# Attention scores from two float32r parts, two heads at a time in the array's row halves

### What is the reference?

```
xn  = layernorm(x)                      # x: (4, 1024, 256), float32
qkv = xn @ w_qkv.T + b_qkv              # 16 heads of 16
s   = softmax(causal(q @ k.T / 4)) @ v  # per head, 1024 x 1024
s   = s @ w_out.T + b_out
g   = silu(moe(xn))                     # 8 experts of 96, top 2, all computed
x   = x + s * g
```

### What does the change do?

Queries and keys are split into two float32r parts in place of three bfloat16 ones; three products of parts make one score. They take 48 rows and, with the shift, 50, so heads 0 and 1 of a quad lie in partitions 0 to 63 of the stack and heads 2 and 3 in partitions 64 to 127. A step now scores two heads (`side` 0 and 1), each into a bank of its own, with 512 columns. Nine such pieces, all full, take the place of the five tiles: 18 steps for a quad in place of 20. The value products take half a piece (256 columns) for four heads, four steps after the scores in place of six. GpSimd no longer computes a third part, ScalarE no second one, and masks are skipped in pieces without a diagonal. The second stack shares its memory with other tensors, so its first load (quad 1) is issued when all expert outputs are done, in the midst of quad 0. Exponentials can run ahead by 10 slots in place of 12.

```diff
-Q_PART = (0, 0, 1, 1, 0, 2)
-K_PART = (0, 1, 0, 1, 2, 0)
+Q_PART = (0, 0, 1)
+K_PART = (0, 1, 0)
-TILES = (((0, 0),), ((1, 0), (7, 896)), ((2, 0), (6, 768)), ((3, 0),), ((4, 0), (5, 512)))
-PV_LAG = QUAD + 2
+CHUNKS = (((0, 0, 512, 0),),
+          ((0, 512, 1024, 0),),
+          ((1, 512, 1024, 0),),
+          ((1, 128, 512, 0), (7, 896, 1024, 384)),
+          ((2, 512, 1024, 0),),
+          ((2, 256, 512, 0), (6, 768, 1024, 256)),
+          ((3, 512, 1024, 0),),
+          ((3, 384, 512, 0), (5, 640, 1024, 128)),
+          ((4, 512, 1024, 0),))
+STEPS = 2 * NCHUNK
+PV_LAG = 4
...
-            qk_parts = sb("qk_parts", [P, 3, QKF, S], BF16, region)
+            qk_parts = sb("qk_parts", [P, 2, QKF, S], F32R, region)
...
+                        if quad == 1:
+                            sp.wait_ge(down_ready, NT)
                         if quad >= 2:
-                            sp.wait_ge(score_ready, NTILE * QUAD * (quad - 1))
+                            sp.wait_ge(score_ready, STEPS * (quad - 1))
...
+                        for side in range(SIDES):
+                            from_ = slice(r + side * HALF // 2, r + (side + 1) * HALF // 2)
+                            for n in range(PAIRS):
+                                at = slice(side * HALF + n * HD, side * HALF + (n + 1) * HD)
+                                sp.dma_start(qs[at], qk[Q_PART[n]][from_, f, :].bitcast(F32)).then_inc(stack_loaded[i], 16)
+                                sp.dma_start(ks[at], qk[K_PART[n]][from_, f + 1, :].bitcast(F32)).then_inc(stack_loaded[i], 16)
...
                     def scores(n):
-                        for j, col in TILES[tile]:
...
+                        for j, q0, q1, col in CHUNKS[chunk]:
+                            for side in range(SIDES):
+                                at = slice(side * HALF, side * HALF + KROWS)
+                                last = nc.tensor.matmul(ps[:, 2 * (n % 2) + side, col:col + q1 - q0],
+                                                        ks[at, p, j * P:(j + 1) * P], qs[at, p, q0:q1],
                                                         start=True, stop=True)
...
                     def weigh_values(n):
...
-                        for j, q0, q1, c0 in pieces(TILES[tile])[piece]:
+                        for j, q0, q1, c0 in pieces(CHUNKS[chunk])[piece]:
                             for h in range(QUAD):
+                                side, p = divmod(h, 2)
                                 last = nc.tensor.matmul(ps[VW * h:VW * (h + 1), 4 + 2 * (quad % 2) + q0 // CH, q0 % CH:q0 % CH + q1 - q0],
                                                         values[:, j, quad * QUAD + h, :],
-                                                        prob_slot(g * QUAD + h)[:, c0:c0 + q1 - q0],
+                                                        prob_slot(2 * g + p)[:, side, c0:c0 + q1 - q0],
...
-                                nc.scalar.activation(prob_slot(n)[:, 0:w], pair[:, 0:w], ACT.Exp).then_inc(exp_done, 1)
-                    act.wait_ge(pv_done, NTILE * NQ - 1)
+                            nc.scalar.activation(prob_slot(n), ps[:, 2 * (n % 2):2 * (n % 2) + 2, :], ACT.Exp).then_inc(exp_done, 1)
+                    act.wait_ge(pv_done, NCHUNK * NQ - 3)
```

More of the change, by code:

```diff
@@ L52 @@
 KROWS = SROWS + 2
+HALF = P // 2
+SIDES = 2
+LOADS = 2 * PAIRS * SIDES + 2 * SIDES
 ROUTE_AT = 4
@@ L57 @@
 OUTPUTS_AFTER = {1: (2, 3), 2: (4,), 3: (5,)}
+OUT_TANH_AT = 4
 NORM_BANK = (6, 7, 6)
@@ L60, with masks_before, pieces, loads_of @@
 LOW_ROW = 32
-TILES = (((0, 0),), ((1, 0), (7, 896)), ((2, 0), (6, 768)), ((3, 0),), ((4, 0), (5, 512)))
-NTILE = len(TILES)
-PV_LAG = QUAD + 2
[L69 to L75, removed]
+CHUNKS = (((0, 0, 512, 0),),
[7 more added lines that the diff above has]
+          ((4, 512, 1024, 0),))
+NCHUNK = len(CHUNKS)
+STEPS = 2 * NCHUNK
+DIAGONALS = tuple(tuple(col for j, q0, _, col in chunk if q0 == j * P) for chunk in CHUNKS)
+PV_LAG = 4
+def masks_before(g):
+    quad, chunk = divmod(g, NCHUNK)
+    return 2 * (quad * sum(map(bool, DIAGONALS)) + sum(map(bool, DIAGONALS[:chunk])))
 def hid_slot(n):
     return (n - FREE_SLOTS) % SLOTS
-def heads_at(quad):
-    return quad % 2 * 2 + quad // 2
 def output_bank(t):
     return (6 if t < NT - 2 else 4) + t % 2
-def pieces(tile):
-    size = tile_width(tile) // QUAD
+def pieces(chunk):
     cut = []
-    for n in range(QUAD):
+    for n in range(2):
         parts = []
[L99 to L105, removed]
+        for j, q0, q1, col in chunk:
+            c0, c1 = max(n * CH // 2, col), min((n + 1) * CH // 2, col + q1 - q0)
+            if c0 < c1:
+                parts.append((j, q0 + c0 - col, q0 + c1 - col, c0))
         cut.append(parts)
     return cut
+def loads_of(i, quads):
+    return 16 * quads * (LOADS + (i and SIDES))
 def build(nc, x, w_qkv, b_qk, b_v, w_out, b_out, w_router, w_gate, w_up, w_down, selector, head_of, out):
@@ L141, in build @@
         with ExitStack() as region:
-            more_probs = sb("more_probs", [P, 2 * KD, S], F32, region)
+            more_probs = sb("more_probs", [P, 2 * KD, SIDES, CH], F32, region)
         ctx.enter_context(nc.sbuf_tensor("keep_xt", [P, 2 * KD, S], F32))
         with ExitStack() as region:
-            qk_parts = sb("qk_parts", [P, 3, QKF, S], BF16, region)
-            qk = [qk_parts[:, n] for n in range(3)]
+            qk_parts = sb("qk_parts", [P, 2, QKF, S], F32R, region)
+            qk = [qk_parts[:, n] for n in range(2)]
         with ExitStack() as region:
             heads = sb("heads", [P, NQ, S], F32, region)
-        ctx.enter_context(nc.sbuf_tensor("keep_qk", [P, 3, QKF, S], BF16))
-        q_stack = [sb(f"q_stack{i}", [KROWS, QUAD, S], BF16) for i in range(2)]
-        k_stack = [sb(f"k_stack{i}", [KROWS, QUAD, S], BF16) for i in range(2)]
+        with ExitStack() as region:
+            raw = sb("raw", [P, 2 * QKF * S], F32, region)
+        ctx.enter_context(nc.sbuf_tensor("keep_qk", [P, 2, QKF, S], F32))
+        q_stack, k_stack = [sb("q_stack0", [P, 2, S], F32R)], [sb("k_stack0", [P, 2, S], F32R)]
+        with ExitStack() as region:
+            q_stack.append(sb("q_stack1", [P, 2, S], F32R, region))
+            k_stack.append(sb("k_stack1", [P, 2, S], F32R, region))
+        with ExitStack() as region:
+            products = sb("products", [P, 3, KD, S], BF16, region)
+        with ExitStack() as region:
+            hid_hi = sb("hid_hi", [P, SLOTS, CH], F32R, region)
+        ctx.enter_context(nc.sbuf_tensor("keep_stack", [P, 4, S], F32))
         values = sb("values", [P, NT, H, VW])
@@ L167, in build @@
         key_max, key_top, key_all = sb("key_max", [P, 1]), sb("key_top", [1, 1]), sb("key_all", [P, 1])
-        bound2, bound, root = (sb(n, [P, NT, H]) for n in ("bound2", "bound", "root"))
+        with ExitStack() as region:
+            bound2, bound = (sb(n, [P, NT, H], F32, region) for n in ("bound2", "bound"))
+        with ExitStack() as region:
+            max_shift = [sb(f"max_shift_{n}", [QUAD * NT, P], F32R, region) for n in ("high", "low")]
+        ctx.enter_context(nc.sbuf_tensor("keep_bound", [P, 2, NT, H], F32))
+        root = sb("root", [P, NT, H])
         middle = sb("middle", [P, H, NT])
@@ L171, in build @@
         exact = sb("exact", [1, 1], I32)
-        shift = [sb(f"shift_{n}", [H * NT, P], BF16) for n in ("high", "low")]
+        shift = [sb(f"shift_{n}", [H * NT, P], F32R) for n in ("high", "low")]
         row_max = sb("row_max", [P, QUAD * NT])
-        max_shift = [sb(f"max_shift_{n}", [QUAD * NT, P], BF16) for n in ("high", "low")]
-        with ExitStack() as region:
-            qk_rest = sb("qk_rest", [P, 2, CH], F32, region)
         with ExitStack() as region:
@@ L185, in build @@
         with ExitStack() as region:
-            hid_hi, hid_lo = (sb(f"hid_{n}", [P, SLOTS, CH], F32R, region) for n in ("hi", "lo"))
+            hid_lo = sb("hid_lo", [P, SLOTS, CH], F32R, region)
         with ExitStack() as region:
-            probs = sb("probs", [P, SLOTS, S], F32, region)
-        with ExitStack() as region:
-            raw = sb("raw", [P, SLOTS * S], F32, region)
+            probs = sb("probs", [P, PIECES, SIDES, CH], F32, region)
         with ExitStack() as region:
@@ L196, in build @@
             res = sb("res", [P, NT, D], F32, region)
-        with ExitStack() as region:
-            products = sb("products", [P, 3, KD, S], BF16, region)
-        ctx.enter_context(nc.sbuf_tensor("keep_probs", [P, SLOTS, S], F32))
+        ctx.enter_context(nc.sbuf_tensor("keep_probs", [P, PIECES, SIDES, CH], F32))
         def prob_slot(n):
-            n = (n + SLOTS) % PROB_SLOTS
-            return probs[:, n] if n < SLOTS else more_probs[:, n - SLOTS]
+            n %= PROB_SLOTS
+            if n < 2:
+                return probs[:, PIECES - 2 + n]
+            if n < PIECES:
+                return more_probs[:, n - 2]
+            return probs[:, n - PIECES]
```

(78 more changed lines are left out.)

111 lines of the change are left out of this document (43 added, 68 removed).

### What does the profiler show before the change?

The page is one execution under the profiler, slowest core; times in us unless marked ns, Lnnn a source line. Parts: engine busy times, 40 slices in busy tenths (PEclk is TensorE's granted clock), DMA queues, the critical chain, the costliest instruction groups (busy, mean ns, idle before and its releaser), DMA issues. The chain is left out here.

```text
span 762.2 us, 16230 instructions
## 1 busy us (share of the span) xinstructions
PE 709.3 (93%) x6184; PEld 434.8 (57%) x6184; DVE 339.9 (45%) x872; ACT 453.6 (60%) x670; POOL 305.8 (40%) x676
## 2 busy tenths in 40 slices
PE   0699999999969999999978999999997999999998
PEld 0577873333957686333576778333386768633358
DVE  6878530400747941320276772040065884123027
ACT  3453259888425327999735324888942532699973
POOL 9553234444325323444344323444432632344434
PEclk9999999999989999999998999999998999999999
DMA  7006531660214271561110644067021337156212
GB/s 244 0 7 82 68 74 26 78 70 2 76 41 60 27 85 57 74 77 22 48 67 6 84 54 87 9 79 86 2 71 46 53 34 86 56 68 78 28 25 89
DMA packets 33907, 44.35 MB, mean 58 GB/s; under 512 B 5747, under 2 KB 20725, under 8 KB 33797
## 3 DMA queue, kind: packets, MB, share of 16 engines
q1 hardware_dynamic: 33796, 42.94, 34.3%
HBM read 13.04 MB, written 4.19 MB: 23 GB/s over the span
## 5 line engine op out<-in xcount | busy, mean ns | idle before, releaser
L855 ACT ACTIVATE probs<-ps 128x1024 f32<-128x1024 f32 (+2 forms) x208 | 194.9, 951 | 19.5 <-PE ps L679 10.1
L679 PE MATMUL ps<-q_stack,k_stack 98*128 98x512 bf16 (+3 forms) x768 | 179.5, 330 | 4.4 <-ACT probs L855 4.4
L1129 POOL TENSOR_SCALAR_AFFINE_SELECT probs<-probs 128x128 f32<-128x128 f32 x352 | 97.1, 296 | 121.7 <-ACT probs L855 121.3
L1029 DVE COPY heads<-ps 128x512 f32<-128x512 f32 x32 | 22.1, 690 | 261.3 <-PE ps L698 254.2
L698 PE MATMUL ps<-probs,values 128*32 128x256 f32 (+5 forms) x2016 | 122.9, 336 | 0.0
L679 PEld LDWEIGHTS ps<-q_stack,k_stack 98*128 98x128 bf16 x768 | 49.2, 97 | 121.1 <-issue 77.0
L1119 POOL TENSOR_TENSOR hid_lo<-hidden,hid_hi 128x512 fp32r<-128x512 f32 x48 | 63.6, 1325 | 136.2 <-ACT hid_hi L805 136.2
L855 ACT ACTIVATE more_probs<-ps 128x1024 f32<-128x1024 f32 (+2 forms) x112 | 101.5, 917 | 13.1 <-PE ps L679 8.9
L797 ACT ACTIVATE act_gate<-ps 128x512 f32<-128x512 f32 x48 | 28.6, 597 | 84.0 <-PE ps L263 84.0
L1129 POOL TENSOR_SCALAR_AFFINE_SELECT more_probs<-more_probs 128x128 f32<-128x128 f32 x160 | 44.5, 292 | 82.3 <-ACT more_probs L855 81.6
L698 PEld LDWEIGHTS ps<-probs,values 128*32 128x32 f32 x2016 | 42.7, 108 | 57.3 <-issue 52.9
(11 more groups left out here) (147 smaller groups left out, 1340.9 us busy)
## 6 DMA issues: line engine op xcount, KB each, us to landing
q_stack<-qk_parts SPq DMA_DIRECT2D x96, 128.0 KB, 5.6
k_stack<-qk_parts SPq DMA_DIRECT2D x96, 128.0 KB, 6.1
tokens<-in_x SPq DMA_DIRECT2D x5, 1024.0 KB, 5.7
res<-in_x SPq DMA_DIRECT2D x4, 1024.0 KB, 5.6
out<-res SPq DMA_DIRECT2D x16, 256.0 KB, 2.2
raw<-in_w_qkv SPq DMA_DIRECT2D x1, 768.0 KB, 7.2
raw<-in_w_gate SPq DMA_DIRECT2D x1, 768.0 KB, 7.7
raw<-in_w_up SPq DMA_DIRECT2D x1, 768.0 KB, 9.0
```

The source lines that it names most:

```text
L679: last = nc.tensor.matmul(ps[:, 2 * (n % 2) + c0 // CH, c0 % CH:c0 % CH + c1 - c0], ks[:, h, j * P:(j + 1) * P], qs[:, h, q0:q0 + c1 - c0] ...
L855: nc.scalar.activation(prob_slot(n)[:, 0:w], pair[:, 0:w], ACT.Exp).then_inc(exp_done, 1)
L1129: last = nc.gpsimd.affine_select(out=diagonal, in_=diagonal, compare_op=ALU.is_ge, fill=0.0, base=0, pattern=[[1, P]], channel_multiplier=-1)
```

### How long did it take before?

| | before |
|---|---|
| time, median of 3 runs | 762.08 us (761.78 to 763.81) |
| profiled execution, span | 762.2 us |
| PE busy, of the span | 709.3 us (93%) |
| ACT busy | 453.6 us (60%) |
| DVE busy | 339.9 us (45%) |
| POOL busy | 305.8 us (40%) |
| score matmuls (L679) | 768, 179.5 us busy |
| value matmul records (L698) | 3072, 187.8 us busy |
| exponentials (L855) | 320, 296.4 us busy |
| attention of the second batch, first exponential to the last value product | 291.8 to 374.2 us |
| in it: PE, ACT and POOL busy | 81.3, 74.4 and 34.9 us of 82.4 |
| one exponential of 1024 columns, of 640 | 1.023 us, 0.703 us |

### What did the forecast say?

The prediction took ACT as the bound or PE's equal in attention, at about 1.03 us a step; 82.4 to 76.5 us, about 6 us in each of four batches, 24 us in all, gave 738 us, range 723 to 763 us.

### Did it help?

The kernel now needs 21.3% more time.

| | before | after |
|---|---|---|
| time, median of 4 runs | 762.75 us | 924.92 us (921.67 to 929.11) |
| ratio, 95% interval | | 1.2131 (1.208 to 1.2182) |
| profiled execution, span | 762.2 us | 926.1 us |
| mean granted clock of TensorE | 0.984 | 0.736 |
| PE, ACT busy | 709.3, 453.6 us | 871.0, 436.1 us |

The kernel became 21% slower, though TensorE runs 5672 matmuls in place of 6184 and ACT and GpSimd have less to do. Of the 19 executions of the kernel before on record here one was slow, 809.71 us at a mean granted clock of 0.844; it has no trace and is left out of the ratios. The attention of a batch took 42.7 us more, about 171 us in four; the rest became some 2 us shorter in a batch. (The 82.4 us of the profile before ended at 374.2 us, ahead of the last value products.)

The account below looks back on a forecast made before the run.

Parts of the forecast that it names:

- The full-clock step: Attention step after the change: PE about 1.0 us, ACT the bound or its equal at about 1.03 us with waits.
- The row halves side by side: Attention scores: two heads' streams in different row halves run together, costing about 0.22 us of streaming instead of 0.43.
- The changes between the forms of the array: PE's switches between score and value matmuls in each attention step: dearer, 0.35 us in place of 0.26.
- The stall at quad 1: Attention, quad 1's stack issued only near 295 us, quad 0 ending near 309.5: about 1.5 us of stall returns.
- The sum: Attention of each batch from 82.4 to 76.5 us: about 6 us in each of four batches, 24 us in all.
- the tail and the split: Tail two value pieces shorter and split of queries and keys lighter: about 1 us saved.
- the 82.4 us it started from: Attention time of each batch in the kernel before, with PE setting the pace at 1.11 us a step.
- The way named to end slower: Attention scores: row halves run in turn, 1.2 us a step, about 4 us more a batch, 778 us; slower overall 0.22.

### Why was the prediction wrong?

The main cause of the 21% is the granted clock of TensorE. At the entry of each attention TensorE waits 1.35 us for VectorE, behind the last expert outputs. There the clock falls from 2.4 to 1.2 GHz, and the changed step does not bring it back before the attention ends, 115 to 120 us later. With that wait filled by independent matmuls a second one shows up, 1.15 to 1.54 us for the second stack's load before quad 1 (at half clock quad 0 lasts so long that the load is in time), and it drops the clock in two batches of four. With both filled, and nothing else changed, the granted clock was 1.00 in all four attentions and the kernel took 738.0 us instead of 924.9 us.

- The full-clock step, forecast at 1.00 us of PE against 1.03 of ACT: right. At full clock it is 0.43 us of scores and 0.57 us of values, and ACT's 1024-column exponentials follow each other every 1.00 us.
- The row halves side by side: right. With the scores issued twice in every step the second pair added 0.23 us for two streams of 512 columns. The Trainium skill says the same of slices of fewer than 128 contraction rows placed in different row groups (TensorE: Matmul & The Clock Gate, Part 3: Packing small matmuls — row/col tiling), and these runs agree.
- The changes between the forms of the array, put at 0.35 us a step: about right, since the step of 1.00 us less 0.23 us for a pair of score streams, as just measured, and the 0.43 us that the prediction took for the values leaves 0.34. The Trainium skill has a drain at each change of tiling mode (TensorEngine Tiling (Array Packing), Key Properties); the trace agrees as far as this sum goes.
- The stall at quad 1, put at 1.5 us a batch: it does not occur in the changed kernel, whose quad 0 is slowed by the clock, but it does, at 1.15 to 1.54 us, once the clock survives the entry. It was priced as 1.5 us of time and is a place where the clock can be lost.
- The sum, 6 us a batch and 738 us: this is the time of the kernel with both waits filled, not of the kernel that was timed. With them filled the attention of the second batch takes 79.2 us against 85.0 before, 5.8 us less; that the total meets the forecast to the microsecond is partly luck, as the 76.5 us are 74 to 75 us of steps and 1.5 us of stall, without the 1 us named for the tail and the split and without the wait at the entry, and the 82.4 us it started from leave out the last value products.
- The step that failed is the silent one that carried the full clock of the kernel before over to the changed kernel: the forecast priced every step at full clock and put a loss of clock at nothing, without a reason. The runs showed 1.73 us a step in place of 1.00, and in the second batch 127.7 us of attention in place of the 79.2 us with both waits filled. The prediction had counted that the scores would stream half as long, and did not ask what that leaves of PE's activity when PE also has to wait.
- The way named to end slower, halves that run one after the other at 1.2 us a step and 778 us: wrong mechanism and too small. The slow step was 1.73 us at half clock. Run one after the other on the whole array the scores do give 1.23 us a step, and 810.3 us (each score then a sum over two heads), which is 115 us better than the changed kernel: the clock held at the entry, and where it fell later it was back in 7 us.

What decides is a wait together with steps that do not win the clock back. The changed step by itself does not lower the clock: after a first quad with doubled scores (which also lasts long enough for the load, so that no wait follows), the unchanged steps of quads 1 to 3 held 1.00 in all four batches, 754.6 us in all. A wait by itself need not lower it, and if it does, the loss can be short. With scores doubled everywhere the same entry wait left the clock at 1.00 in all four batches, 799.1 us in all; with those of the first quad doubled it dropped the clock in one batch of four, for 21 us. And filling only the entry wait kept the clock in two batches of four, 816.8 us: the other two fell at the stack wait. The Trainium skill states that the low clock is the array's default and that activity releases it (TensorE: Matmul & The Clock Gate, What's actually happening). The traces agree in that the low clock lasted until other work came; they add that 115 us of changed steps without a gap did not release it, though the same steps kept a clock that was up.

How much of this the row halves do beyond shortening the score stream stays open. Full-array scores of half the width, with the same 1.73 us step at half clock, also stayed low to the end in two batches, after waits of over 6 us, and took 871.1 us; so a low clock can last without row halves. But that same kernel held the clock through entry waits of some 1.5 us in all four batches, where the changed kernel lost it after 1.35 us in all four, and it was back after 7 us in one batch and after 41 us in another, where the changed steps were never back before the end. And with steps of the same 1.23 us, doubled scores in row halves took 21 us to win the clock back, full-array scores 7 us. Streamed time alone does not account for these differences. What sets how soon a low clock ends is open too: the kernel before with half-wide bfloat16 scores was back after some 3.5 us, the one time it fell. Of these kernels only the changed one and those with filled waits were timed more than once. It wasn't tried to remove the two waits themselves, by an earlier load or an earlier expert output; they were filled, so the runs do not separate the wait that is gone from the dense work put in its place.

### What carries over to other kernels?

When a change shortens TensorE's streams in a stretch, its clock can no longer be taken from the profile before: look for every wait in that stretch, even one of 1.35 us, and price as a rival the whole rest of the stretch at half clock after it, 1.73 against 1.00 us a step here. Waits at the entry of such a stage are worth filling with independent matmuls, or (not tried here) moving into a dense stage; 3.65 us of them a batch was worth 187 us in all. In a profile whose PE is busy everywhere, read the granted clock before the busy share.

### What was not expected of the hardware?

- At half clock the step needed no idle time to stay there: PE was busy for 115.25 us of 115.25 after the fall in the second batch, at a granted clock of 0.50 throughout.
- The same kernel, in one execution, can hold the clock over the stack wait in one batch and lose it in another: with the entry filled, batches 1 and 2 held (waits of 1.15 and 1.31 us), 3 and 4 fell (1.54 and 1.43 us), and four runs of it lay within 815.6 to 818.3 us.
- Work that only repeats scores made the kernel faster: 799.1 against 924.9 us with every score issued twice, and 754.6 us with those of one quad in four.
